# V copies moved behind the third tile's probabilities, first pair tiles scaled by chunks, last text rows made behind the first scores

### What does this kernel compute?

```python
# 8 images of 224x224 in patches of 7x7 -> 1024 tokens each, with 77 text tokens: 1101 tokens of width 256
h = einsum(patches, W) + b + pos                    # tokenizer
h = concatenate([h, txt], axis=1)
# attention, one head of width 256, on layernorm(h), in float32
q, k, v = x @ Wq.T + bq, x @ Wk.T + bk, x @ Wv.T + bv
scores = where(mask, q @ k.T / 16, -1e9)            # mask: q[:, 0] != 0 and k[:, 0] != 0, by row
h = h + where(mask, softmax(scores), 0) @ v @ Wo.T + bo
# then two of eight experts (256 -> 512 -> 256, gelu) for each image, and a layernorm
h = h + ffn(layernorm(h))
```

### Which lines change?

ScalarE copies the high part of the first V tile of a chunk behind the third tile's `PT_hi`, the next exponential and `scaled_x2`, and no longer ahead of `PT_hi`. In the preparation, `stage` goes ahead of the V copies. GpSimd multiplies the first two tiles by `R` in column chunks of 384, 384 and 256, the first two of each during chunk 1, the last behind `static_k` of chunk 2, with the second tile's last part and `add_bo` behind VectorE's `low_k`. Pieces 24 and 25 of `pp` (the last 104 text rows) are computed by TensorE behind the first scores, into other banks, and are copied behind the first exponential and the first shift; two V products take other banks too. Their stores, and the load of the third tile, go behind the loads of the text V and of the mask.

```diff
@@ -644,7 +644,6 @@
             write_text(1)
             write_piece(23)
             write_text(2)
-            write_piece(24)
             write_text(3)
             write_text(4)
             sp.wait_ge(tv_mask, NXT)
@@ -652,14 +651,15 @@
             with nc.allow_non_contiguous_dma("a mask of 616 tokens, once"):
                 sp.dma_start(mt[0:full * P, :].rearrange("(k p) o -> p (k o)", p=P), mk5[:, 0:full]).then_inc(mk_out, 16)
                 sp.dma_start(mt[full * P:NTX, :], mk5[0:NTX - full * P, full:full + 1]).then_inc(mk_out, 16)
-            write_piece(25)
-            sp.wait_ge(mk_out, 32)
-            load_pairs(2)
             sp.wait_ge(tv_out[0], 32)
             sp.wait_ge(tv_out[1], 32 * (NXT - 1))
             load_text_v(0)
+            sp.wait_ge(mk_out, 32)
             with nc.allow_non_contiguous_dma("a mask of 616 tokens, once"):
                 sp.dma_start(maskt[0:NTXT, :], mt.rearrange("(b p) o -> p (b o)", p=NTXT)).then_inc(mk_out, 16)
+            write_piece(24)
+            write_piece(25)
+            load_pairs(2)
             for s in range(3):
                 sp.wait_ge(st_out[s], 16 * ((PIECES - 1 - s) // 3 + 1))
             for t in range(3, NB * NT):
@@ -837,6 +837,14 @@
                 x = buf[0:r, t % 3, 0:NIMG]
                 pool.tensor_tensor(x, x, r_at(b)[0:r], ALU.mult).then_inc(ppr_done, 1)
 
+            def first_pairs(t, c):
+                pool.wait_ge(ld_pp[t], 32)
+                pool.wait_ge(r_done, c + 1)
+                cols = slice(c * CW, min(NIMG, (c + 1) * CW))
+                m = pool.tensor_tensor(buf[:, t, cols], buf[:, t, cols], R0[:, cols], ALU.mult)
+                if c == NC - 1:
+                    m.then_inc(ppr_done, 1)
+
             def add_bo(b, c):
                 t = b * NT + c * TC
                 for j in range(TC):
@@ -879,9 +887,18 @@
             for c in range(NC):
                 ln1(0, c)
                 static_k(0, c)
-                add_bo(0, c)
-            scaled_pairs(0)
-            scaled_pairs(1)
+                if c == 1:
+                    add_bo(0, c)
+                    for part in range(2):
+                        first_pairs(0, part)
+                        first_pairs(1, part)
+                elif c == 2:
+                    first_pairs(0, c)
+                    pool.wait_ge(k_lo, c + 1)
+                    first_pairs(1, c)
+                    add_bo(0, c)
+                else:
+                    add_bo(0, c)
             pool.wait_ge(pp_a, PIECES)
             pool.memset(K1[:, :, S:SE].bitcast(F32), 0.0).then_inc(k_pad, 1)
 
@@ -1029,11 +1046,12 @@
                     act.wait_ge(g_ready, DH * i + hd + 1)
                     act.activation(G_hi[:, g, hd, 0:w], ps[:, banks[hd], 0:w], ACT.Copy).then_inc(g_hi, 1)
 
-            def piece(n, r, w):
+            def piece(n, r, w, bank=None):
+                bank = 2 * (n % 2) if bank is None else bank
                 act.wait_ge(pp_ready, pieces_before(n) + 1)
                 if n >= 3:
                     act.wait_ge(st_out[n % 3], 16 * (n // 3))
-                act.activation(stage_at(n, w, r), ps[0:r, 2 * (n % 2), 0:w], ACT.Copy).then_inc(pp_a, 1)
+                act.activation(stage_at(n, w, r), ps[0:r, bank, 0:w], ACT.Copy).then_inc(pp_a, 1)
 
             def take_quarter(q):
                 act.wait_ge(quarter_ready, q + 1)
@@ -1152,17 +1170,17 @@
             piece(15, P, NTX // 2)
             high_g(3, 1, NTX - 512, (6, 7))
 
-            def txt_piece(n):
+            def txt_piece(n, bank=None):
                 k = (n - 2 * NIT) // 2
-                piece(n, tx_rows(k), 512 if n % 2 == 0 else tx_span(k)[1])
+                piece(n, tx_rows(k), 512 if n % 2 == 0 else tx_span(k)[1], bank)
 
             txt_piece(16)
             copy_VP(2, 6)
             copy_VP(3, 7)
             txt_piece(17)
+            stage(0, 1)
             for j in range(TC):
                 split_v(0, 0, j)
-            stage(0, 1)
             txt_piece(18)
             copy_VP(4, 6)
             copy_VP(5, 7)
@@ -1178,20 +1196,20 @@
             txt_piece(22)
             high_tv(1)
             txt_piece(23)
+            stage(0, 2)
             for j in range(TC):
                 split_v(0, 1, j)
-            stage(0, 2)
             high_tv(2)
-            txt_piece(24)
             high_tv(3)
             copy_rstd(0, 2, 5)
             high_tv(4)
-            txt_piece(25)
             high_q(0, 2, 5)
             high_k(0, 2)
             split_v(0, 2, 0)
             split_v(0, 2, 1)
             exp_tile(0, 0, 0)
+            txt_piece(24, AUX)
+            txt_piece(25, T2)
             act.wait_ge(tv_out[0], 32)
             act.wait_ge(tv_out[1], 32 * (NXT - 1))
 
@@ -1217,13 +1235,11 @@
                         high_k(b + 1, c)
                     if j < 2 and t + j >= 2 and (t + j - 2) % NT:
                         scaled_x2(t + j - 2)
-                    if j == 1 and has_next:
-                        split_v(b + 1, c, 0)
                     if j == 2:
                         if t % NT:
                             scaled_x2(t)
                         if has_next:
-                            for k in range(1, images(c)):
+                            for k in range(images(c)):
                                 split_v(b + 1, c, k)
                             if b * NC + c < NG1:
                                 take_group(b * NC + c)
@@ -1327,11 +1343,12 @@
 
         @block.vector
         def _(dve):
-            def piece(n, r, w):
+            def piece(n, r, w, bank=None):
+                bank = 2 * (n % 2) + 1 if bank is None else bank
                 dve.wait_ge(pp_ready, pieces_before(n) + 2)
                 if n >= 3:
                     dve.wait_ge(st_out[n % 3], 16 * (n // 3))
-                dve.tensor_copy(stage_at(n, 2 * w, r)[:, w:2 * w], ps[0:r, 2 * (n % 2) + 1, 0:w]).then_inc(pp_d, 1)
+                dve.tensor_copy(stage_at(n, 2 * w, r)[:, w:2 * w], ps[0:r, bank, 0:w]).then_inc(pp_d, 1)
 
             def low_pos(s):
                 for h in range(DH):
@@ -1660,7 +1677,6 @@
             for j in range(TC):
                 low_v(0, 1, j)
             embedded(2)
-            piece(24, tx_rows(4), 512)
             low_tv(2)
             text_value(3, 7)
             text_value(4, 6)
@@ -1670,9 +1686,10 @@
             static_q(0, 2, 5)
             low_q(0, 2, 5)
             low_k(0, 2)
-            value_sum(0, 2, 0, 7)
-            value_sum(0, 2, 1, 4)
+            value_sum(0, 2, 0, 4)
+            value_sum(0, 2, 1, 5)
             shift(0, 0, 0)
+            piece(24, tx_rows(4), 512, OB)
             chunk_mask(0, 2)
             low_v(0, 2, 0)
             low_v(0, 2, 1)
@@ -2035,6 +2052,20 @@
                 pair_free(n)
                 r, g, at = tx_rows(k), k // 4, (k % 4) * P
                 three(ps[0:r, 2 * (n % 2), 0:w], [[G[:, g, h, at:at + r] for h in range(DH)] for G in (G_hi, G_lo)],
+                      [halves(Y, lo, w) for Y in (XT_hi, XT_lo)]).then_inc(pp_ready, 1)
+
+            def last_txt_pos(bank):
+                k = NXT - 1
+                r, g, at = tx_rows(k), k // 4, (k % 4) * P
+                for h in range(2):
+                    three(ps[0:r, bank + h, 0:512], [[G[:, g, e, at:at + r] for e in range(DH)] for G in (G_hi, G_lo)],
+                          [halves(Y, h * 512, 512) for Y in (XP_hi, XP_lo)]).then_inc(pp_ready, 1)
+
+            def last_txt_txt(bank):
+                k = NXT - 1
+                lo, w = tx_span(k)
+                r, g, at = tx_rows(k), k // 4, (k % 4) * P
+                three(ps[0:r, bank, 0:w], [[G[:, g, e, at:at + r] for e in range(DH)] for G in (G_hi, G_lo)],
                       [halves(Y, lo, w) for Y in (XT_hi, XT_lo)]).then_inc(pp_ready, 1)
 
             def quarter(q):
@@ -2261,27 +2292,27 @@
             pe.wait_ge(v_sum, 5)
             embed(0, 6, 4)
             embed(0, 7, 4, D)
-            txt_pos(4)
             pe.wait_ge(tv_f, 2)
             txt_values(3, 7)
             pe.wait_ge(tv_f, 3)
             txt_values(4, 6)
             pe.wait_ge(v_sum, 6)
             spread_rstd(0, 2, 5)
-            txt_txt(4)
             pe.wait_ge(h_done, 8)
             keys(0, 2, 4)
             pe.wait_ge(r_done, 3)
             queries(0, 2, 5)
-            pe.wait_ge(tv_f, 4)
-            values(0, 2, 0, 7)
             pe.wait_ge(k_mul, 3)
-            values(0, 2, 1, 4)
-            pe.wait_ge(pp_a, PIECES)
-            pe.wait_ge(pp_d, dve_pieces(PIECES - 1))
+            values(0, 2, 0, 4)
+            pe.wait_ge(q_lo, 3)
+            values(0, 2, 1, 5)
+            pe.wait_ge(pp_a, PIECES - 2)
+            pe.wait_ge(pp_d, dve_pieces(PIECES - 3))
             scores_of(0, 0, 0)
+            pe.wait_ge(tv_f, NXT)
+            last_txt_pos(AUX)
             pe.wait_ge(v_sum, NIT)
-            pe.wait_ge(tv_f, NXT)
+            last_txt_txt(T2)
 
             def body(b, c, has_next):
```

(3 more changed lines are left out.)

### Where does the old version spend its time?

The page is one execution under the profiler, slowest core; times in us unless marked ns, Lnnn a source line. Parts: engine busy times, 40 slices in busy tenths (PEclk is TensorE's granted clock), DMA queues, the critical chain, the costliest instruction groups (busy, mean ns, idle before and its releaser), DMA issues.

```text
span 1138.2 us, 21420 instructions
## 1 busy us (share of the span) xinstructions
PE 1059.3 (93%) x7576; PEld 1024.8 (90%) x7576; DVE 902.6 (79%) x2029; ACT 604.7 (53%) x1227; POOL 633.5 (56%) x892
## 2 busy tenths in 40 slices
PE   6999599999999989999899898899999999999998
PEld 5889499898998989988899897899999999999998
DVE  3555788888888888888888765788888898888885
ACT  3344245544555445554445444666766766766752
POOL 1341356677666776777776654653554453453541
PEclk9999799998999999999999998999999999999999
DMA  6234332222222222222222220503030321303000
GB/s 188 111 114 163 99 92 63 81 71 73 72 72 80 63 81 76 67 81 73 71 80 69 76 72 11 167 28 101 24 110 20 105 72 57 106 29 97 29 26 28
DMA packets 72750, 88.18 MB, mean 77 GB/s; under 512 B 29732, under 2 KB 57076, under 8 KB 72644
## 3 DMA queue, kind: packets, MB, share of 16 engines
q1 hardware_dynamic: 71012, 86.29, 24.7%
q10 hardware_dynamic: 1632, 0.53, 0.2%
HBM read 65.69 MB, written 21.11 MB: 76 GB/s over the span
## 4 chain that ended last, share of the span: by engine, by line
PE 79%; DVE 13%; issue 3%; ACT 2%; DMA 1%; POOL 1%; SPq 0%; DVEq 0%; ACTq 0%; POOLq 0%
PE ps L1889 28%; PE ps L1975 21%; PE ps L2416 17%; PE ps L1882 6%; DVE vf L1459 2%; DVE PT_lo L1688 2%; DVE Z L1515 2%; DVE vf L1456 1%; DVE st L1522 1%; PE ps L1908 1%; PE ps L1923 1%; ACT V L973 1%; PE ps L1929 1%; DVE h_lo L1761 1%; DVE buf L1489 1%
## 5 line engine op out<-in xcount | busy, mean ns | idle before, releaser
L1975 PE MATMUL ps<-V,PT_hi 128*128 128x256 f32 (+1 forms) x1296 | 257.2, 298 | 12.7 <-DVE Z L1515 9.0
L1975 PEld LDWEIGHTS ps<-V,PT_hi 128*128 128x128 f32 (+1 forms) x1296 | 210.3, 196 | 16.6 <-DVE Z L1515 11.3
L1975 PE MATMUL ps<-V,PT_lo 128*128 128x256 f32 (+3 forms) x648 | 190.3, 294 | 0.0
L838 POOL TENSOR_TENSOR buf<-buf,R 128x1024 f32<-128x1024 f32 (+1 forms) x72 | 162.5, 2257 | 10.1 <-DMA buf<-pp 8.5
L2416 PE MATMUL ps<-w_hi,h_hi 128*128 128x256 f32 (+1 forms) x576 | 166.3, 289 | 1.9 <-DVE h_lo L1761 1.6
L2416 PE MATMUL ps<-w_hi,h_lo 128*128 128x256 f32 (+1 forms) x576 | 161.6, 281 | 0.0
L1293 ACT ACTIVATE gel<-ps,b_sb 128x384 f32<-128x384 f32 (+1 forms) x192 | 106.4, 554 | 103.7 <-PE ps L1889 83.7
L2416 PE MATMUL ps<-w_lo,h_hi 128*128 128x256 f32 (+1 forms) x576 | 161.2, 280 | 0.0
L1006 ACT ACTIVATE buf<-buf,smax 128x1101 f32<-128x1101 f32 (+1 forms) x72 | 87.7, 1218 | 131.3 <-DVE smax L1489 130.4
L1761 DVE TENSOR_TENSOR h_lo<-gel,h_hi 128x384 fp32r<-128x384 f32 (+1 forms) x192 | 122.3, 679 | 26.7 <-ACT h_hi L1296 26.6
L952 POOL TENSOR_SCALAR ve<-mv 128x1 f32<-128x1 f32 (+1 forms) x72 | 22.3, 310 | 208.5 <-DVE mv L1774 208.5
(11 more groups left out here) (329 smaller groups left out, 2542.9 us busy)
## 6 DMA issues: line engine op xcount, KB each, us to landing
buf<-pp SPq DMA_DIRECT2D x64, 512.0 KB, 3.2
w_raw<-in_L_ffn_W SPq DMA_DIRECT2D x31, 512.0 KB, 5.2
out<-yb SPq DMA_DIRECT2D x64, 128.0 KB, 1.7
pp<-Z SPq DMA_DIRECT2D x12, 512.0 KB, 2.6
pp<-Z SPq DMA_DIRECT2D x8, 308.0 KB, 4.4
buf<-pp SPq DMA_DIRECT2D x64, 38.5 KB, 3.3
buf<-pp SPq DMA_DIRECT2D x8, 308.0 KB
b_raw<-in_L_ffn_b SPq DMA_DIRECT2D x16, 128.0 KB, 6.0
```

Of the source, the lines that this page charges most:

```text
L838: pool.tensor_tensor(x, x, r_at(b)[0:r], ALU.mult).then_inc(ppr_done, 1)
L1975: m = pe.matmul(ps[0:r, OB, 0:D], PT[0:kr, kt, 0:r], v_at(lo, b, kt, kr), start=(n == 0), stop=(n == 3 * NT - 1))
```

### How fast was the old version?

| what | before |
|---|---|
| measured time, median of 3 (range) | 1140.93 us (1140.13 to 1141.71) |
| time of the profiled execution; its span | 1139.88 us; 1138.2 us |
| TensorE busy | 1059.3 us, 93% |
| VectorE busy | 902.6 us, 79% |
| GpSimd / ScalarE busy | 633.5 / 604.7 us |
| mean granted clock of TensorE | 0.967 |
| TensorE waits for `PT_lo` ahead of the line L1929 (V of the next batch), 150 to 600 us | 26.4 us in 19 waits |
| 27 matmuls of L1975 from 400.88 us, and from 439.97 us | 4.72 us; 3.35 us |
| TensorE waits at 135.79 us for K (L1436), at 141.90 us for the exponential | 6.30 us; 3.01 us |

### What did the forecast say?

TensorE was taken to bound the kernel. Wait (15 us) and clock (12 us) were taken as 25 us together, the preparation as 6 us: 1140.9 - 25 - 6 = 1110 us, between 1099 and 1123 us.

### Faster or slower?

Faster: a run takes 2.2% less time than it did.

The changed kernel takes 1115.87 us (1115.15 to 1117.72), against 1141.2 us for the kernel before on the same chip: ratio 0.9782, 95% interval 0.9765 to 0.9799. It is 25.3 us faster; 31 us were forecast, with a range of 1099 to 1123 us. The profiled execution took 1116.27 us and has a span of 1114.5 us, 23.7 us less than before.

What follows compares the result with a forecast made beforehand.

Steps and rivals of the forecast that it cites:

- The wait: TensorE's wait for PT_lo of the third tile, in 21 chunks preparing the next batch: VectorE begins PT_lo 0.74 us earlier, 15 us.
- The clock: Behind the shortened waits TensorE's clock stays up: some 14 chunks can win 1.4 us each, 0.85 us kept, 12 us.
- what VectorE would leave of the clock's gain: VectorE works without pause behind that point: TensorE gets about 0.85 us of 1.4 us before a 0.5 us wait appears.
- The preparation: Before the first scores: scaling by chunks takes 4.7 us off low_k's path, text rows move, some given back; 6 us.
- The expected collision: In the preparation, low_k of chunk 1 now collides with GpSimd and gives some of the gain back; no size of its own.
- The expected cost of late stores: In the preparation, late stores give back some of the gain; no size of its own.
- The text rows behind the first scores: The last text rows, 3.5 us of TensorE, move into the 3 us in which it waited for the exponential.
- The strongest way to the other side: Turned tile not ready earlier; third V copy delays low_v 0.42 us in 21 chunks, 9 us; preparation's gain eaten: 1150 us.

### Why was the prediction right in its causes and 6 us too hopeful?

The main cause of the 25 us is one copy of 0.42 us on ScalarE that stood in front of another. ScalarE held the copy of V's high part until VectorE had made V, and only then copied the third tile's probabilities, which had lain ready (once the copies were moved, `PT_hi` was copied before VectorE had made V). With those copies moved alone, the kernel before went from 1140.95 to 1120.92 us. The rest, 5 us, comes from the preparation, most of it from GpSimd's scaling of the first two tiles by chunks.

- The wait. The forecast was that TensorE's wait for `PT_lo` ahead of the V product of the next batch would be 0.74 us less in each of 21 chunks, 15 us. Measured: the waits ahead of the V product fell from 29.6 to 11.2 us, 0.88 us each. Right, a little low.
- The clock. The forecast was that the shorter wait, 0.7 to 0.95 us, would no longer be followed by a fall of TensorE's clock. Right: before, 12 of 15 waits of 1.40 to 1.77 us were followed by a granted clock of 0.5, and none of six of 0.93 to 1.07 us; after, with waits of up to 0.86 us, none of 21. With matmuls whose result nobody reads put into the old wait in all 21 chunks, the clock stayed at 1.00 behind it as well and the kernel took 1133.74 us, 7.4 us less, though the wait's cause was untouched. The Trainium skill, "TensorE: Matmul & The Clock Gate", section "What's actually happening", says that the array runs at 1.2 GHz unless activity releases it to 2.4 GHz; the trace agrees, with windows at 0.50 and at 1.00.
- The step that failed is a size: what VectorE would leave of the clock's gain. The forecast said that it "gives TensorE only about 0.85 us of it before a wait of 0.5 us appears", 12 us for the clock, and 25 us for wait and clock together; moving the V copies alone gave 20.0 us. It reckoned with 14 slow places where there were 12. The V products and the 27 matmuls behind them did become 17.9 us shorter (103.1 to 85.2 us). But in the 20 chunks between the first and the last of those V products, wait and matmuls together won 34 us, and the chunks became only 19.4 us shorter (473.2 to 453.8 us). The forecast had allowed for one new wait of 0.5 us in 14 chunks, 7 us. Half of the 14.6 us lost are new waits for `PT_lo` ahead of the next tile's attention matmuls: over all 21 chunks they rose from 2.1 to 10.3 us, up to 0.96 us each, and they came in chunks without a fall too, since an earlier `PT_lo` and a faster TensorE meet the same VectorE. One or two V products and 27 matmuls later TensorE is back, and VectorE still has shift, value sums, three low parts, `finish` and moments to do. VectorE's busy share in those chunks rose from 87% (410.2 of 473.2 us) to 91% (412.6 of 453.8 us).
- What else was lost there. Another 3.8 us of the 14.6 us went into the two embedding matmuls ahead of the new wait (0.24 us before, 0.40 to 0.50 us after in most chunks, some of it a wait for ScalarE's `pst`), and 1.3 us into the nine attention matmuls behind it, 1.14 to 1.18 us and not 1.07 us. The rest went in smaller pieces. Only the new waits were in the forecast's sum.
- The preparation. Forecast 6 us, measured 5.1 us. VectorE's `low_k` took 5.31 us beside GpSimd's scaling of two whole tiles, and 0.49 us once these went by chunks around it; with the whole tiles put back `low_k` took 5.00 us and the kernel 1120.18 us, 4.3 us more (in the profiled executions the first of the V products started 3.3 us later, of which 0.9 us was there ahead of the scaling). The expected collision was there too: the `low_k` of chunk 1, now beside GpSimd, took 0.99 us and not 0.61 us. The Trainium skill, "SBUF — State Buffer", section "Who interferes with whom", says that a VectorE instruction with two SBUF inputs contends with a GpSimd instruction that reads SBUF. The trace agrees: `low_k` reads `Kf` and `K`, GpSimd `buf` and `R`, and `low_k` went from 5.31 to 0.49 us. The expected cost of late stores was there: VectorE waited 2.16 us for the last text rows' stores, queued behind the mask's transfer of 9.7 us. With the stores put first that wait was gone, and the kernel took 1115.16 us, within the scatter. The first scores came 5.9 us earlier (135.79 to 129.87 us), but the third tile, whose load stands behind the same transfer, was scaled at 144.50 us and not at 143.65 us, and of the 5.9 us the first of the V products got 4.5 us beside the 0.8 us that it had from the V copies.
- The text rows behind the first scores. TensorE did fill its wait for the exponential with them, and its clock, 0.50 to 145 us before, was back at 1.00 from 134 us. For the whole this gained next to nothing in the time: with the scaling put back but the rows behind the scores, 1120.18 us; with neither, 1120.92 us. In the profiled executions the first of the V products came 1.2 us earlier by these rows, the earlier `stage` and the other moves together. What the rows give once the scaling goes by chunks was not tried alone.

The strongest way to the other side, that the turned tile was not ready earlier, did not happen: after the change `PT_hi` was copied while VectorE still worked on V.

### What carries over to other kernels?

Where an engine runs in order, look for an instruction that waits for a slow partner in front of one whose input is ready; its price is not its 0.42 us but the whole wait it passes on, 0.88 us in each chunk here, and, on TensorE, the clock behind it. Price that wait at the next engine: where VectorE was 87% busy, 19.4 us were left of 34 us that TensorE won at one place, and 7.75 us of 16.3 us where only the clock was mended. So count on about half in such a case, and find the next wait for VectorE before you add up the rest. A long GpSimd instruction beside a VectorE instruction with two SBUF inputs on the critical path is worth cutting into parts or moving behind it, as `low_k` with 5.31 and 0.49 us shows. And look for what stands behind the work that you bring forward: here a transfer of 9.7 us held the third tile back.

### What did the runs show of the hardware that I had not expected?

- The clock did not fall behind every long wait. In the third chunks of a batch, waits of 1.69 to 1.77 us were followed by 0.5 at 6 of 7 places before, and not at the seventh (494.50 us). With unread matmuls put only into the other chunks' waits, it was 4 of 7, with the same 1.7 us.
- `low_k` was held through both of GpSimd's instructions of 2.3 us (5.0 us in the kernel with whole tiles, GpSimd's two together 4.63 us), not through one. In chunk 1, beside four GpSimd instructions of 1.06 us, it took 0.99 us, where it took 0.61 us alone: there it came in between them.
- The span behind the last of those V products became 1.0 us longer (503.0 to 504.0 us). It differs by more between kernels with the same instructions there: it is 505.3 us in the kernel before with all 21 waits filled, and 506.1 us in the kernel after with the tiles scaled whole. So a difference of 1 or 2 us in the time need not come from the place that was changed.
